# At most two copies of the values in flight, and the projection weights in six pieces

### What does this kernel compute?

```python
for i in range(DEPTH):            # 6 layers, 16 heads of 64, DIM 128
    x = attn_layer(shift_tokens(x), Wqkv[i], q_scale[i], k_scale[i], Wo[i]) + x
    x = ffn_layer(shift_tokens(x), ln_g[i], ln_b[i], W1[i], b1[i], W2[i], b2[i]) + x

def attn_layer(x, Wqkv, qs, ksc, Wo):
    q, k, v = jnp.split(x @ Wqkv, 3, -1)          # Wqkv is 128 x 3072
    ...                                           # l2norm, scales, rotation of q and k
    out = local_attention(q, k, v)                # windows of 32 queries
    return out.transpose(0, 2, 1, 3).reshape(b, n, INNER) @ Wo

def look(t):                                      # keys and values of a window:
    p = jnp.pad(t, ((0, 0), (0, 0), (1, 0), (0, 0), (0, 0)))
    return jnp.concatenate([p[:, :, :nw], p[:, :, 1:]], axis=3)   # the window before, and its own
```

### Which lines change?

The copy of a half is split: `keep` stores it, and `window` is called once for each of its four DMAs. Ahead of the third, SyncE waits until the first two have landed. The weights of the next layer go in six DMAs of 256 KB, each issued once the one before has landed and the conversion of the same chunk of the present layer is over: two at the start of a body, two between the halves, two at its end. The scales have a load of their own.

```diff
-            def load_wqkv(l):
-                sp.dma_start(stage[:, 0:3 * INNER], a["wqkv"][l, :, :]).then_inc(S["loaded_wqkv"], 16)
-                sp.dma_start(stage[:, 3 * INNER:3 * INNER + 4 * DH],
-                             a["scales"][l:l + 1, :].to_broadcast([P, 4 * DH])).then_inc(S["loaded_wqkv"], 16)
+            def load_scales(x):
+                if x.there and x.n == 0 and x.layer < DEPTH - 1:
+                    sp.wait_ge(S["rot_ready"], (x.layer + 1) * 2)
+                    sp.dma_start(stage[:, 3 * INNER:3 * INNER + 4 * DH],
+                                 a["scales"][x.layer + 1:x.layer + 2, :].to_broadcast([P, 4 * DH])).then_inc(S["loaded_wqkv"], 16)
+            def load_chunk(x, n):
+                if not (x.there and x.n == 0 and x.layer < DEPTH - 1):
+                    return
+                sp.wait_ge(S["conv_lo"], x.layer * 6 + n + 1)
+                if n > 0:
+                    sp.wait_ge(S["loaded_chunk"], 16 * (x.layer * 6 + n))
+                cols = slice(weight_chunk(n) * CK, (weight_chunk(n) + 1) * CK)
+                sp.dma_start(stage[:, cols], a["wqkv"][x.layer + 1, :, cols]).then_inc(S["loaded_chunk"], 16)
...
-                sp.wait_ge(S["v_kept"], 16 * (2 * x.u + half + 1))
-                for r in range(2):
-                    for e in range(2):
...
+            def window(x, half, part):
...
+                r, e = part // 2, part % 2
...
+                if part == 1:
+                    sp.wait_ge(S[f"vw_in{slot(x, half)}"], landed(x, half) - 32)

             def body(x, y):
-                if x.there and x.n == 0 and x.layer < DEPTH - 1:
-                    sp.wait_ge(S["conv_lo"], (x.layer + 1) * 6)
-                    sp.wait_ge(S["rot_ready"], (x.layer + 1) * 2)
-                    load_wqkv(x.layer + 1)
+                load_scales(x)
+                load_chunk(x, 0)
+                load_chunk(x, 1)
                 if turns(y):
                     sp.wait_ge(S["wo_done"], y.u + 1)
                     load_wo(y.layer + 1)
-                window(x, 0)
-                window(x, 1)
+                keep(x, 0)
+                window(x, 0, 0)
+                window(x, 0, 1)
+                window(x, 0, 2)
+                window(x, 0, 3)
+                load_chunk(x, 2)
+                load_chunk(x, 3)
+                keep(x, 1)
+                window(x, 1, 0)
+                window(x, 1, 1)
+                window(x, 1, 2)
+                window(x, 1, 3)
                 if turns(y):
                     sp.wait_ge(S["y_done"], y.u + 1)
                     load_ffn(y.layer + 1)
+                load_chunk(x, 4)
+                load_chunk(x, 5)
...
-                need(act, S["loaded_wqkv"], layer * 32 + 32)
+                need(act, S["loaded_chunk"], 16 * ((layer - 1) * 6 + n + 1))
                 need(act, S[user], count)
                 f.high_weights(nc, weight_chunk(n))
```

More of the change, by code:

```diff
@@ L936, in local_transformer @@
         S = {n: stack.enter_context(nc.semaphore("t_" + n)) for n in (
-            "loaded_wo", "loaded_ffn", "xs_hi_ready", "xs_lo_ready", "projected", "rotated", "squared", "summed",
+            "loaded_wo", "loaded_ffn", "loaded_chunk", "xs_hi_ready", "xs_lo_ready", "projected", "rotated", "squared", "summed",
             "ss_floored", "logged", "rooted", "rn_steps", "added", "scaled", "turned", "turned_out", "v_projected",
@@ L1005, in load_ffn, with keep @@
                 sp.dma_start(wb[:, INNER:], a["wb_all"][l, :, INNER:]).then_inc(S["loaded_ffn"], 16)
-            def load_wqkv(l):
-                sp.dma_start(stage[:, 0:3 * INNER], a["wqkv"][l, :, :]).then_inc(S["loaded_wqkv"], 16)
-                sp.dma_start(stage[:, 3 * INNER:3 * INNER + 4 * DH],
-                             a["scales"][l:l + 1, :].to_broadcast([P, 4 * DH])).then_inc(S["loaded_wqkv"], 16)
-            def window(x, half):
+            def load_scales(x):
[11 more added lines that the diff above has]
+                sp.dma_start(stage[:, cols], a["wqkv"][x.layer + 1, :, cols]).then_inc(S["loaded_chunk"], 16)
+            def keep(x, half):
                 if not x.there:
@@ L1017, in window @@
                 need(sp, S["v_out"], x.u * 4 + 2 * half + 2)
-                if x.u < SLOTS // 2:
-                    need(sp, S["vw_zeroed"], (slot(x, half) + 1) * (NWIN // 2))
-                need(sp, S["valued"], (x.u - 1) * 4)
                 kept = v_d[x.u % 2, :, :]
                 sp.dma_start(kept[half * P:(half + 1) * P, :], v[:, half, :]).then_inc(S["v_kept"], 16)
-                sp.wait_ge(S["v_kept"], 16 * (2 * x.u + half + 1))
-                for r in range(2):
-                    for e in range(2):
[L1026 to L1031, removed]
+            def window(x, half, part):
+                if not x.there:
+                    return
+                kept = v_d[x.u % 2, :, :]
+                if part == 0:
+                    if x.u < SLOTS // 2:
+                        need(sp, S["vw_zeroed"], (slot(x, half) + 1) * (NWIN // 2))
+                    need(sp, S["valued"], (x.u - 1) * 4)
+                    sp.wait_ge(S["v_kept"], 16 * (2 * x.u + half + 1))
+                r, e = part // 2, part % 2
+                rows = slice(r * KEYS + e * WIN, r * KEYS + (e + 1) * WIN)
+                w = 0 if e == 1 or half == 1 else 1
+                first, last = half * P + (w + e - 1) * WIN, (half + 1) * P + (e - 1) * WIN
+                sp.dma_start(windows(slot(x, half))[rows, w:4, r, :],
+                             kept[first:last, r * CK:(r + 1) * CK].rearrange("(w p) n -> p w n", p=WIN))\
+                    .then_inc(S[f"vw_in{slot(x, half)}"], 16)
+                if part == 1:
+                    sp.wait_ge(S[f"vw_in{slot(x, half)}"], landed(x, half) - 32)
@@ L1060, in scale_rotation @@
             def scale_rotation(layer):
-                need(pool, S["loaded_wqkv"], layer * 32 + 32)
+                need(pool, S["loaded_wqkv"], layer * 16 + 32)
                 need(pool, S["rotated"], (layer - 1) * NSEQ * 16)
```

### What does the profiler show before the change?

How to read it: one execution, slowest core, us unless ns; L and a number is a source line. 1 busy time by engine, 2 the same in 40 slices (tenths; PEclk the granted TensorE clock), 3 DMA queues, 4 the chain that set the end, 5 groups by cost and what they waited for, 6 DMA issues and landing times.

```text
span 641.1 us, 18887 instructions; the slowest of 8 cores (624.0 to 641.1 us)
## 1 busy us (share of the span) xinstructions
PE 529.2 (83%) x7658; PEld 408.6 (64%) x7658; DVE 453.1 (71%) x988; ACT 359.3 (56%) x716; POOL 329.2 (51%) x301
## 2 busy tenths in 40 slices
PE   0973437679997989899898899988989989899975
PEld 0763332456775767777677677776767768677753
DVE  3299883763985777887777787776677888777612
ACT  2332223423683676666766667665666677766543
POOL 3060322941884555666655656555474675745510
PEclk9985655665997999999999999998899999999997
DMA  7731003530126162333713337134354330543400
GB/s 148 239 82 54 3 3 78 182 98 10 56 69 174 30 182 53 110 91 111 206 45 96 96 109 211 49 99 92 109 155 106 91 101 4 160 102 92 109 2 8
DMA packets 25382, 61.15 MB, mean 95 GB/s; under 512 B 3920, under 2 KB 7248, under 8 KB 24528
## 3 DMA queue, kind: packets, MB, share of 16 engines
q1 hardware_dynamic: 25296, 59.95, 34.5%
HBM read 47.09 MB, written 12.85 MB: 93 GB/s over the span
## 4 chain that ended last, share of the span: by engine, by line
PE 58%; POOL 9%; issue 8%; DVE 5%; ACT 2%; POOLq 0%; DVEq 0%; ACTq 0%
PE bank L1680 10%; PE bank L1741 9%; PE bank L1780 8%; PE bank L1807 6%; POOL qk L1082 5%; PE bank L1846 5%; PE bank L1718 5%; PE bank L1764 4%; PE bank L1797 3%; POOL qk L1072 3%; PE bank L1735 3%; PE bank L1856 2%; PE bank L1751 2%; ACT kT L1202 1%; DVE rot_a L1411 1%
## 5 line engine op out<-in xcount | busy, mean ns | idle before, releaser
L1072 POOL TENSOR_TENSOR qk<-rot_a,rot_b 128x512 f32<-128x512 f32 x96 | 125.1, 1309 | 55.8 <-DVE rot_b L1417 38.0
L1082 POOL TENSOR_TENSOR qk<-qk,rn 128x512 f32<-128x512 f32 x96 | 101.1, 1063 | 67.7 <-DVE rn L1442 66.0
L1091 POOL TENSOR_TENSOR pr<-pr,prec 128x512 f32<-128x512 f32 x48 | 55.2, 1149 | 79.9 <-DVE prec L1476 79.9
L1411 DVE TENSOR_TENSOR rot_a<-bank,rot 128x512 f32<-128x512 f32 x96 | 66.2, 689 | 31.6 <-PE bank L1680 28.1
L1193 ACT ACTIVATE sq<-bank 128x512 f32<-128x512 f32 x96 | 57.3, 597 | 52.4 <-DVE rot_b L1417 47.2
L1680 PE MATMUL bank<-w_hi,xs_hi 128*128 128x512 f32 x144 | 70.7, 491 | 11.6 <-ACT sq L1193 8.1
L1718 PE MATMUL bank<-ident,qk 128*128 128x128 f32 x384 | 61.3, 283 | 8.3 <-POOL qk L1082 4.0
L1417 DVE TENSOR_TENSOR rot_b<-bank,rot 128x512 f32<-128x512 f32 x96 | 65.2, 680 | 0.0
L1425 DVE TENSOR_REDUCE ss<-sq 128x8 f32<-128x512 f32 x96 | 63.1, 678 | 1.2
L1718 PEld LDWEIGHTS bank<-ident,qk 128*128 128x128 f32 x384 | 46.6, 145 | 25.9 <-POOL qk L1082 16.2
L1741 PE MATMUL bank<-kT,qT 64*32 64x64 f32 x3072 | 58.4, 228 | 3.5 <-issue 3.5
(11 more groups left out here) (217 smaller groups left out, 1085.6 us busy)
## 6 DMA issues: line engine op xcount, KB each, us to landing
value_scratch<-v SPq DMA_DIRECT2D x24, 512.0 KB, 3.2
stage<-in_wqkv SPq DMA_DIRECT2D x6, 1536.0 KB, 6.8
vw_first<-value_scratch SPq DMA_DIRECT2D x36, 256.0 KB, 4.8
vw_last<-value_scratch SPq DMA_DIRECT2D x36, 256.0 KB, 5.1
d_band<-in_band SPq DMA_DIRECT2D x8, 512.0 KB, 7.6
wb<-in_wb_all SPq DMA_DIRECT2D x6, 576.0 KB, 5.8
wb<-in_wb_all SPq DMA_DIRECT2D x6, 512.0 KB, 4.6
vw_first<-value_scratch SPq DMA_DIRECT2D x12, 192.0 KB, 4.0
```

The source lines that it names most:

```text
L1072: nc.gpsimd.tensor_tensor(qk[:, c % QK_SLOTS, :], rot_a[:, c % 2, :], rot_b[:, c % 2, :], ALU.add)\
L1082: nc.gpsimd.tensor_tensor(y, y, rn[:, x.q, 8 * c:8 * c + 8].unsqueeze(2).to_broadcast([P, 8, DH]), ALU.mult).then_inc(S["scaled"], 1)
L1091: nc.gpsimd.tensor_tensor(y, y, prec[:, k % 2, :].unsqueeze(2).to_broadcast([P, NPAIR, KEYS]), ALU.mult).then_inc(S["normed"], 1)
L1411: nc.vector.tensor_tensor(rot_a[:, c % 2, :].rearrange("p (h d) -> p h d", h=8), ps_proj[c % 2][:, :].rearrange("p (h d) -> p h d", h=8), ...
```

### What were the times without the change?

| | before |
|---|---|
| time, median of 3 | 640.77 us |
| time of the profiled execution | 643.09 us |
| span of its slowest core (core 1) | 641.1 us |
| spans of the eight cores | 624.0 to 641.1 us |
| mean granted TensorE clock, by core | 0.901 to 0.921 |
| TensorE matmuls busy | 529.2 us, 83% |
| VectorE busy | 453.1 us, 71% |
| ScalarE busy | 359.3 us, 56% |
| GpSimd busy | 329.2 us, 51% |
| DMA | 61.15 MB, mean 95 GB/s |
| q1, the queue of the data | 34.5% of the 16 DMA engines' span |
| q8, the queue of instructions | 61 packets, 1.00 MB |

### What did the forecast say?

The prediction took TensorE, busy 83% of the span, to bound the six layers. From 640.8 us it took 4 us of unexplained waits saved and added 1 us for delays at the turns: about 638 us, range 631 to 646 us.

### Faster or slower?

Slower: a run takes 2.9% more time than it did.

The kernel got slower: 651.51 us (median of 4 runs, 650.33 to 657.7) against 640.10 us beside it (4 runs, 637.72 to 642.16), 11.4 us more. The ratio, from undisturbed runs alone, is 1.0288, 95% interval 1.0221 to 1.0355, and rests on two runs of the changed kernel, 657.7 and 659.21 us (a fifth run, not in the median), while the three in which one half of the chip (four cores) was over 1% longer at a lower clock took only 650.33 to 651.54 us. The quotient of the medians is 1.018, and the profiled execution, at 651.54 us, stands there too; the loss is known as 2 to 3%, no closer.

The account below looks back on a forecast made before the run.

Parts of the forecast that it names:

- That no DMA bounded the kernel before, and TensorE did: In the six layers: TensorE busy 83% of the span; shortening or moving copies or weight transfers saves nothing by itself.
- The prediction's remark that GpSimd is most of the rest of the chain: In the six layers: most of the chain besides TensorE is rotation and scaling on GpSimd, which no DMA feeds.
- just fits: Where a layer begins: second half's last copies land at 330.1 plus about 1 us of issuing; TensorE weighs it at 331.59.
- The charge of 0 to 2 us: Added time over the five turns, for the second half's store waiting on copies and a chunk; 1 us in the sum.
- The way to the other side: Last copies 1.5 us late at five turns, unexplained waits unchanged: 640.8 + 7.5, about 648 us; slower by over 0.5%: 0.20.
- that price: The 7.5 us added to 640.8 for copies landing late at five turns, giving about 648 us.
- That a third to a half of the unexplained waits would go, 3 to 5 us: TensorE's waits for nothing the profile shows, 9.4 us in six pieces, shrink with two copies in flight and 256 KB transfers.
- That these waits are instruction fetches held up by data: TensorE's 9.4 us of unexplained waits read as instruction fetches, on their own DMA queue, held behind data; not proven by trace.

### Why was the prediction wrong?

The main cause of the measured outcome: at each turn of a layer (the body in which a layer begins) the copies of the second half of the values land too late for TensorE, because SyncE has to wait for a piece of the weights and then for the first pair of copies before it can go on. TensorE's waits for these copies rose from 0 to 7.6 us on average over the cores, 10.1 us on the slowest. With the third and fourth piece of the weights moved behind these copies and all else kept, the waits were gone and the kernel was back at the time of before (ratio 0.9975, 0.9935 to 1.0015).

- **That no DMA bounded the kernel before, and TensorE did.** Right. That was true because at a turn the last copies had been issued 16.1 us after the wb load (the weights of the output projection, which SyncE issues just ahead of the first half's store) and the matmuls that read them come about 30 us after it; a copy takes about 5 us. The prediction's remark that GpSimd is most of the rest of the chain was a misreading: the page of the profile before has 58% for TensorE, 9% for GpSimd and 8% for waits for nothing shown.
- **That the delay at the turn "just fits", for 0 to 2 us in all.** This is the step that failed. The prediction added up the chain of transfers that SyncE now waits for, up to the second half's last copies. Counted from the first copies of the first half, I put 22.4 us of transfers and about 1 us of issuing against TensorE's need at 23.9 us, half a microsecond of slack. At a turn read on core 5 the five transfers took 3.52 + 4.79 + 3.58 + 5.12 + 5.01 = 22.0 us, as forecast, but the last landed after 24.5 us: the term that was sized too small is the issuing and waking between the links, 2.5 us and not 1. And TensorE was ready at 22.7 us, 1.2 us earlier than on core 1 before, where it had lost 1.15 us to an unexplained wait just ahead. The charge of 0 to 2 us became 7.6 us of waiting. Nor is half a microsecond any slack where the last issue, at a median of 25.5 us after the wb load, comes as late as 28.9 us at one of the 32 turns.
- **The way to the other side, 1.5 us late at each of five turns with the unexplained waits staying as they are.** This is the mechanism that the runs showed: 7.6 us on average over the cores, 1.0, 2.2, 2.1 and 2.3 us at four turns (in the first body nothing of a layer before is waiting, and in the last layer no weights are loaded), with unexplained waits of 7.9 us against 8.4. That 7.5 us had been put for it is partly luck, as it was 1.5 us at five turns. I gave it 648 us and too little chance; it came to 651.5 us.
- **What that price left out.** TensorE's clock. After waits of 2.84 and 3.18 us for the copies it ran at half clock, and 32 matmuls took 1.94 instead of 1.08 us. Summed over stretches of 1 us from 160 to 620 us, one minus the granted clock came to 12.0 us on core 5, the slowest of the changed kernel's profile, against 3.7 us on that core before and 8.5 us on core 1, the slowest before. On average over the cores it was 6.8 us against 6.3, so this weighs on the slowest core, which sets the time, and not on all.
- **That a third to a half of the unexplained waits would go, 3 to 5 us.** Right at one place, and wrong as a sum: over all, the change took 0.5 us off 8.4 us. The first body became 3.6 us shorter (44.7 to 41.1 us), and the unexplained wait in it fell from 2.7 to 0.9 us on average. At two other matmuls such waits came up instead, from 0.0 to 1.8 us and from 0.4 to 1.7 us. Nor was it the 1.5 MB of weights that had made the wait in the first body: on seven of the eight cores before, the instruction packet that ended it (next point) had landed before the first packet of those weights moved.
- **That these waits are instruction fetches held up by data.** The traces show the first half. In the eight kernels' profiles every one of TensorE's 588 waits of over 0.15 us for nothing shown, on whatever core, stands at one of 29 of its 7658 matmuls; neighbouring places are 122 to 128 matmuls apart or a multiple of about that. And each wait ended 1.1 to 1.8 us after a packet of 16,384 bytes had landed from the queue of instructions, a lag that only one in eleven of TensorE's matmuls at large has. The second half is supported and not proven: in the 3 us before the packets that ended such waits in the layers, data kept 64% of the DMA engines busy on average, and 41% before the other instruction packets; and when only the issuing of the pieces was changed, none waiting for the one before, the waits rose from 7.9 to 13.0 us. TensorE's timeline on core 7 of the kernel before, between two of them:

```profile
361.81 0.38 PE L1718 MATMUL bank<-ident,qk 128*128 128x128 f32 x2 [0.57 <-issue]
361.95 0.46 PE L1751 MATMUL bank<-negmax,ident_r 128*128 128x512 f32 x1
362.88 0.39 PE L1735 MATMUL bank<-mask,ident_b 128*128 128x512 bf16 x1 [0.47 <-ACT kT L1202]
363.20 1.10 PE L1741 MATMUL bank<-kT,qT 64*32 64x64 f32 x64
364.23 0.66 PE L1764 MATMUL bank<-ident,pr 128*128 128x128 f32 x4
364.72 0.38 PE L1735 MATMUL bank<-mask,ident_b 128*128 128x512 bf16 x1
365.03 0.98 PE L1741 MATMUL bank<-kT,qT 64*32 64x64 f32 x54
366.99 0.41 PE L1741 MATMUL bank<-kT,qT 64*32 64x64 f32 x10 [0.98 <-issue]
```

From the first wait to the second there are 2 + 1 + 1 + 64 + 4 + 1 + 54 = 127 matmuls, each with its weight load: 254 instructions. Between two other such waits of that core, at 400.12 and 406.87 us, it is 27 + 1 + 4 + 6 + 4 + 1 + 1 + 64 + 4 + 1 + 13 = 126, or 252. The queue of instructions moved 1.00 MB in 61 packets, about 16 KB each. The Trainium skill, "Runtime: NRT & Kernel Launch", section "Instruction fetch mechanics", says that an engine's instructions are refilled in blocks of 16 KiB, 256 instructions, over a DMA queue of its own; both counts and the packets agree. The same page calls the cost of passing from one block to the next mostly hidden; here it wasn't always, with single waits of up to 4.6 us in the changed kernel.

What stays open is why a fetch comes late in one variant and not in another. One piece of 256 KB between the halves, with hardly any waiting for copies, left 10.4 us of unexplained waits and a ratio of 1.0117; none or both of the two pieces there left 7.7 and 7.9 us. The difference sits at two matmuls, in the turns to layers 1 and 4: 2.6 and 1.5 us on average with one piece, 3.0 and 2.1 us with both pieces issued and not waited for, 0.9 and 0.1 us in the changed kernel. Which transfer holds up the fetch there was not isolated.

### What carries over to other kernels?

Ahead of a wait added to a queue that issues in order, look at what stands behind it: here two waits, each harmless alone (1.0021 and 0.9955), added up along the queue and made the last transfer of a chain late. Compute the landing of the last link against the instruction that reads it, with each link as measured at that place, and count as slack only what is left beyond the scatter, here 3.4 us between the median and the latest of 32 issues. Put transfers whose need lies a whole body away, as the weights of the next layer, behind those that are wanted in this body; moving two lines did that and gave the time back.

### What did the runs show of the hardware?

Four copies at once did not each take much longer than two: 4.8 and 5.1 us median before for the copies of 256 KB, 4.2 and 4.4 us with two in flight. So halving the copies in flight shortened each by only 0.6 to 0.7 us, and the four of a half, from the first issue, took some 1.74 + 4.8 = 6.5 us before and some 4.66 + 4.1 = 8.8 us with the pacing, by the issuing times of two turns and the page's medians.

The busy share of the DMA engines does not tell how many bytes they move. In the changed kernel it was 0.98 at 232 GB/s, from 500.0 to 502.2 us on core 5, with packets of 2 KB and, for the feed-forward weights, of 4.5 KB. Before, it was 0.96 at 393 GB/s in a stretch of core 1 in which nothing but the 1.5 MB of weights moved, in packets of 12 KB:

```profile
201.50:203.50 2.00, 1.96 (x18) 0.50 0.96 393
```

TensorE can wait for its own instructions: 8.4 us on average over the cores before and up to 4.6 us at once after the change, and each such wait ended 1.1 to 1.8 us after a 16 KB packet of the queue of instructions had landed. The profile shows them as "issue", always at some of the same 29 matmuls.
